# First attention: how four of eight steps mix values, and the turn back

**Profile.** One profiled execution on the slowest core, in us unless ns is written; L12 is line 12 of the kernel. 1 busy time (PEld: TensorE's weight loads), 2 busy tenths in 40 slices (PEclk: granted clock), 3 DMA queues, 4 the chain that ended last, 5 costly groups with the idle time before them and its releaser, 6 DMA issues.

```text
span 113.6 us, 2205 instructions
## 1 busy us (share of the span) xinstructions
PE 100.9 (89%) x824; PEld 64.7 (57%) x827; DVE 77.6 (68%) x169; ACT 66.9 (59%) x128; POOL 47.7 (42%) x75
## 2 busy tenths in 40 slices
PE   5998987999999999988879888899999999999810
PEld 2344546466767746464559665687888775324400
DVE  0001526597988445595679974589589999999981
ACT  5003653986686954946488558467476667577140
POOL 7500016899998499004352073030012350827300
PEclk9999999999999999999999999999999999999996
DMA  3999994000000000000000000000000000000004
GB/s 107 382 378 419 434 417 189 0 0 0 0 6 0 3 0 3 6 0 0 0 3 6 0 0 6 0 0 0 0 0 6 0 0 0 0 3 0 0 0 92
DMA packets 2826, 6.99 MB, mean 61 GB/s; under 512 B 1280, under 2 KB 1408, under 8 KB 2688
## 3 DMA queue, kind: packets, MB, share of 16 engines
q1 hardware_dynamic: 2272, 6.72, 15.3%
q10 hardware_dynamic: 544, 0.13, 0.5%
HBM read 6.59 MB, written 0.26 MB: 60 GB/s over the span
## 4 chain that ended last, share of the span: by engine, by line
PE 73%; DVE 11%; ACT 9%; issue 3%; POOL 1%; ACTq 0%; DVEq 0%; POOLq 0%
PE PS L717 9%; PE PS L718 9%; PE PS L725 7%; PE PS L399 5%; PE PS L332 4%; PE PS L410 4%; PE PS L366 4%; PE PS L314 4%; PE PS L584 3%; PE PS L356 3%; PE PS L424 3%; PE PS L733 2%; ACT shared_f L818 2%; DVE shifted L1276 1%; PE PS L381 1%
## 5 line engine op out<-in xcount | busy, mean ns | idle before, releaser
L717 PE MATMUL PS<-xf,up_hi 128*128 128x512 f32 x44 | 17.8, 405 | 0.2 <-DVE xf L1433 0.2
L718 PE MATMUL PS<-xf,up_lo 128*128 128x512 f32 x44 | 17.3, 394 | 0.0
L1485 DVE TENSOR_TENSOR shared_h<-PS,shared_f 128x512 f32<-128x512 f32 x22 | 15.0, 683 | 3.4 <-ACT shared_f L997 3.1
L997 ACT ACTIVATE shared_f<-PS 128x512 f32<-128x512 f32 x22 | 13.1, 596 | 6.4 <-PE PS L718 6.3
L804 ACT ACT_TABLE_LOAD x9 | 11.5, 1283 | 0.9 <-PEq L1702 0.7
L1274 DVE TENSOR_REDUCE top<-PS 128x8 f32<-128x512 f32 x12 | 8.3, 688 | 2.2 <-PE PS L399 1.9
L717 PEld LDWEIGHTS PS<-xf,up_hi 128*128 128x128 f32 x44 | 8.3, 188 | 2.2 <-issue 0.4
L718 PEld LDWEIGHTS PS<-xf,up_lo 128*128 128x128 f32 x44 | 8.3, 188 | 1.8
L1276 DVE TENSOR_TENSOR shifted<-PS,top 128x512 f32<-128x512 f32 x12 | 8.3, 691 | 0.4
L1095 POOL TENSOR_SCALAR up_w<-up_w,pack_a_sb 128x896 f32<-128x896 f32 (+1 forms) x3 | 8.0, 2671 | 0.0
L725 PE MATMUL PS<-shared_h,down_w 128*64 128x512 f32 x32 | 7.8, 605 | 0.0
(11 more groups left out here) (208 smaller groups left out, 214.2 us busy)
## 6 DMA issues: line engine op xcount, KB each, us to landing
shared_x<-x_dram SPq DMA_DIRECT2D x3, 512.0 KB, 7.1
up_w<-pack_d_dram SPq DMA_DIRECT2D x1, 1408.0 KB, 11.3
shared_x<-x_dram SPq DMA_DIRECT2D x2, 576.0 KB, 4.1
pack_c_sb<-pack_c_dram SPq DMA_DIRECT2D x1, 796.5 KB, 12.8
shared_x<-x_last_dram SPq DMA_DIRECT2D x2, 288.0 KB, 5.5
pack_b_sb<-pack_b_dram SPq DMA_DIRECT2D x1, 455.0 KB, 8.5
down_w<-pack_e_dram SPq DMA_DIRECT2D x1, 352.0 KB, 13.0
pack_a_sb<-pack_a_dram SPq DMA_DIRECT2D x1, 162.0 KB, 5.5
```

The lines of the kernel that those rows point to most:

```text
L717: mm(up, up_hi[:, at:at + P], moving, start=True, stop=False)
L718: mm(up, up_lo[:, at:at + P], moving, start=False, stop=True).then_inc(sem("up_mm"), 1)
L997: f(gate[:, n % UPBUF, :], PS[:, UP_BANKS[n % UPBUF][0], :], ACT.Silu).then_inc(sem("gated"), 1)
L1485: v.tensor_tensor(hh[:, ch, :, g * HC:(g + 1) * HC], PS[:, UP_BANKS[n % UPBUF][1], :].rearrange("q (s c) -> q s c", s=2), gate[:, n % UPBU ...
```

**Old kernel.**

| | before |
|---|---|
| time, median of 3 runs | 115.31 us (115.19 to 116.15) |
| span of the profiled execution | 113.6 us |
| mean granted TensorE clock | 0.992 |
| TensorE matmul busy | 100.9 us (89%) |
| TensorE weight load busy | 64.7 us (57%) |
| VectorE busy | 77.6 us (68%) |
| ScalarE busy | 66.9 us (59%) |
| chain that ended last | TensorE 73%, VectorE 11%, ScalarE 9%, issue 3% |

**Reference program.**

```python
q, k, v = ...                                  # (B=16, 8 heads, 1 window, 64 tokens, 8 features)
scores = jnp.einsum('bhwqd,bhwkd->bhwqk', q, k) * scale
attn = jax.nn.softmax(scores, axis=-1)
out = jnp.einsum('bhwqk,bhwkd->bhwqd', attn, v)
out = out.transpose(0, 2, 3, 1, 4).reshape(B, N, D)
return jnp.einsum('bnd,ed->bne', out, proj_w) + proj_b
```

**Patch.** The values tile `vo` moves into a part of `shared_h`, where each group of two heads has a band of 32 columns (18 of them used), and its clearing covers 2048 columns instead of 1152. In steps 0 to 3 the operands of the mix change places: a band of `vo` (128 x 32) is stationary and 64 columns of `probs` stream, and the four groups write four bands of 32 partitions of bank 4. The result stands with features on the partitions. So ScalarE copies the bank (128 x 512) to SBUF in its pass 4, TensorE turns it in four pieces (`mixed_to_tokens`, pass 6), and VectorE divides out of that in pass 6 (`divide_tokens1`) where it divided in pass 5. Steps 4 to 7 mix as before. `mixed_to_features` of the first half comes after the turn and the mix of pass 7, not ahead of them; its copy on ScalarE comes in pass 6, not 5; `project1(0)` comes after the last turn, not ahead of it.

```diff
@@ -27,6 +27,7 @@
 P = 128
 B, C, IMG, PATCH = 16, 3, 128, 16
 GRID = IMG // PATCH
+QUAD = 32
 N = GRID * GRID
 D = 64
 HALF = 64
@@ -153,7 +154,8 @@
         k_slots = shared_h[:, 0:W8 * SLOTS * N].rearrange("q (w h n) -> q w h n", w=W8, h=SLOTS)
         q_groups = sb("q_groups", [P, W8, 2, N])
 
-        vo = sb("vo", [P, 2, W8, 4, 2, HD + 1])
+        vo = shared_h[:, W8 * SLOTS * N:W8 * SLOTS * N + 2 * W8 * 4 * QUAD].rearrange("q (p w c k) -> q p w c k", p=2, w=W8, c=4)
+        mixed_sb = shared_h[:, 2 * W8 * SLOTS * N:2 * W8 * SLOTS * N + COLS]
         r1 = sb("r1", [P, W8, HEADS])
         top = sb("top", [P, 2, HEADS])
         shifted = sb("shifted", [P, 2, COLS])
@@ -247,7 +249,7 @@
 
         def vo_part(h2, p, g):
 
-            return vo[HALF * h2:HALF * h2 + HALF, p, 4 * g:4 * g + 4, :, h2, 0:HD]
+            return vo[HALF * h2:HALF * h2 + HALF, p, 4 * g:4 * g + 4, :, h2 * (HD + 1):h2 * (HD + 1) + HD]
 
         def vo3_part(h2, p, g):
             return vo3[HALF * h2:HALF * h2 + HALF, p, 4 * g:4 * g + 4, :, h2, 0:FHD]
@@ -416,14 +418,30 @@
                     pe.wait_ge(sem("v1_dve"), w // 4 + 1)
                 pe.wait_ge(sem("att1_probs"), w + 1)
                 wide = 2 * (HD + 1)
+                if w < 4:
+                    for s in range(2):
+                        p, tile = (w ^ s) % 2, (w % 4) // 2 * 2 + s
+                        for ch in range(4):
+                            col = (2 * s + ch % 2) * P + (ch // 2) * HALF
+                            t = mm(PS[QUAD * ch:QUAD * ch + QUAD, 4, (2 * tile + p) * HALF:(2 * tile + p + 1) * HALF],
+                                   vo[:, p, (w // 2) * 2 + s, ch, :], probs[:, w % 2, col:col + HALF], start=True, stop=True)
+                    t.then_inc(sem("att1_mixed"), 1)
+                    return
                 for ch in range(4):
                     for s in range(2):
                         of, to = w ^ s, HALF * ((w ^ s) % 2)
                         at = ((w % 4 // 2 * 2 + s) * 4 + ch) * wide
                         col = (2 * s + ch % 2) * P + (ch // 2) * HALF
                         t = mm(PS[to:to + HALF, 4 + w // 4, at:at + wide], probs[:, w % 2, col:col + HALF],
-                               vo[:, of % 2, (w // 2) * 2 + s, ch].rearrange("q e d -> q (e d)"), start=True, stop=True)
+                               vo[:, of % 2, (w // 2) * 2 + s, ch, 0:wide], start=True, stop=True)
                 t.then_inc(sem("att1_mixed"), 1)
+
+            def mixed_to_tokens():
+
+                pe.wait_ge(sem("att1_mixed_out"), 1)
+                for k in range(4):
+                    t = tp(PS[:, 4, k * P:(k + 1) * P], mixed_sb[:, k * P:(k + 1) * P], ident)
+                t.then_inc(sem("att1_mixed_turned"), 1)
 
             def mixed_to_features(name, bank, g):
 
@@ -477,10 +495,12 @@
             turn1(1)
             for w in range(3, W8):
                 scores1(w)
+                turn1(w - 1)
+                if w == 6:
+                    mixed_to_tokens()
+                mix1(w - 2)
                 if w == W8 - 1:
                     mixed_to_features("att1", BACK1_BANKS[0], 0)
-                turn1(w - 1)
-                mix1(w - 2)
 
             def open_scores2(g):
 
@@ -488,8 +508,8 @@
                     mm(PS[:, g, 0:HC].rearrange("q (w n) -> q w n", n=N), ident_r[:, :],
                        bias_parts[:, n].unsqueeze(1).to_broadcast([P, 4, N]), start=(n == 0), stop=(n == 1), skip_group_check=True)
 
+            turn1(W8 - 1)
             project1(0)
-            turn1(W8 - 1)
             mix1(W8 - 2)
             ffn_up("ffn2", h2, FFN2_UP_BANKS, 0)
             mix1(W8 - 1)
@@ -890,7 +910,10 @@
                     values1(1)
                 if w in (3, 4):
                     up_high(w - 3)
-                if w == W8 - 3:
+                if w == 4:
+                    act.wait_ge(sem("att1_mixed"), 4)
+                    f(mixed_sb[:, :], PS[:, 4, :], ACT.Copy).then_inc(sem("att1_mixed_out"), 1)
+                if w == W8 - 2:
                     attended_copy1(0)
                 if w == W8 - 2:
                     up_high(2)
@@ -1044,12 +1067,12 @@
             g_.memset(minus_half[:, :], -0.5)
             g_.memset(squares_eps[:, :, D:D + 1], EPS_RMS)
             g_.memset(v2[:, :, D:D + 1], 1.0)
-            g_.memset(vo[:, :, :, :, :, :], 0.0).then_inc(sem("vo_set"), 1)
+            g_.memset(vo[:, :, :, :, :], 0.0).then_inc(sem("vo_set"), 1)
 
             for h2_ in range(2):
 
                 pool.wait_ge(sem("vo_set"), h2_ + 1)
-                g_.memset(vo[HALF * h2_:HALF * h2_ + HALF, :, :, :, h2_, HD:HD + 1], 1.0).then_inc(sem("vo_set"), 1)
+                g_.memset(vo[HALF * h2_:HALF * h2_ + HALF, :, :, :, h2_ * (HD + 1) + HD:(h2_ + 1) * (HD + 1)], 1.0).then_inc(sem("vo_set"), 1)
 
             pool.wait_ge(sem("vo_set"), 3)
             g_.memset(vo3[:, :, :, :, :, :], 0.0).then_inc(sem("vo_set"), 1)
@@ -1288,6 +1311,16 @@
                                 rec.unsqueeze(3).to_broadcast([P, 4, heads, size]), ALU.mult)\
                     .then_inc(sem(name + "_divided"), 1)
 
+            def divide_tokens1():
+
+                ve.wait_ge(sem("att1_mixed_turned"), 1)
+                mix = PS[:, 4, :].rearrange("q (c k) -> q c k", k=QUAD)[:, :, 0:2 * (HD + 1)].rearrange("q c (e d) -> q c e d", e=2)
+                rec = r1[:, 0:4, :].rearrange("q w (c e) -> q (w c) e", e=2)
+                v.reciprocal(rec, mix[:, :, :, HD]).then_inc(sem("att1_recip"), 1)
+                ve.wait_ge(sem("att1_recip"), 1)
+                v.tensor_tensor(on[:, 0:4, :].rearrange("q w (c e d) -> q (w c) e d", e=2, d=HD), mix[:, :, :, 0:HD],
+                                rec.unsqueeze(3).to_broadcast([P, 16, 2, HD]), ALU.mult).then_inc(sem("att1_divided"), 1)
+
             ve.wait_ge(sem("pack_a_loaded"), 16)
             v.tensor_scalar(pos_b[:, :], a("pos"), a("ln_b"), None, ALU.add).then_inc(sem("biases_made"), 1)
             sum_squares("ln0", 0)
@@ -1318,8 +1351,8 @@
                     first_slots1(1, range(3))
                 if w == 3:
                     values1(1)
-                if w == 5:
-                    divide("att1", 4, 0, HEADS, HD)
+                if w == 6:
+                    divide_tokens1()
 
             def residual1(g):
                 bank, at = PROJECT_AT[g]
```

**Effect.** Run time went up by 0.9%.

| | before | after |
|---|---|---|
| time, median of 20 runs each | 115.29 us | 116.40 us |
| ratio after to before | | 1.009, 95% interval 1.0062 to 1.0118 |
| span of the profiled execution | 113.6 us | 116.0 us |
| mean granted TensorE clock | 0.992 | 0.985 |
| TensorE matmul busy | 100.9 us | 101.3 us |

What follows compares the result with a forecast made beforehand. TensorE was taken to bound the kernel where the change acts. The eighth exponential, at 37.5 + 0.4 + 0.85 = 38.75 us against 37.80, would come about 0.95 us later with all behind it: 116.2 us, range 115.4 to 117.1.

Steps and rivals of the forecast that it cites:

- The sum for the eighth exponential: End of the changed steps on ScalarE: 37.5 + 0.4 + 0.85 = 38.75 us against 37.80, about 0.95 us later.
- the larger term is ScalarE's order: ScalarE's pass 6: attended copy (0.4 us) and third up_high (0.9) now precede the eighth exponential, ending near 38.7 us.
- The eighth turn and the projection hide under that wait: TensorE, end of the half: both were to fit inside the eighth exponential's delay of about 0.95 us.
- The copy's wait: ScalarE's pass 4: the new copy, behind the second up_high, ends about 0.2 us after TensorE wants it.
- The turns, 0.59 us: TensorE's chain: four added turns of the copied mix result cost 0.59 us.
- The mixes: TensorE, steps 0 to 3: a mix takes 0.50 us for 0.58; about 0.15 us comes back.
- VectorE follows closely: Reason for the small yield of faster mixes: VectorE's shift comes closely behind on the chain; about 0.15 us returns.
- The way to the other side: Steps 0 to 3: bands wholly side by side, mix about 0.25 us, paying for turns and copy: 114.9 us; no chance given.
- The larger clearing of `vo`: Early in the kernel: clearing more columns of the values tile was said to be hidden, with no cost.

**Why the prediction was right or wrong.**

**The main cause.** The changed kernel is 0.9% slower (116.40 for 115.29 us) because the new form puts a copy on ScalarE and four turns on TensorE's path, and the copy stands behind a rounding of expert weights in ScalarE's queue, so that TensorE waits. The whole loss lies in one stretch of the profiled execution, from VectorE's row maximum of step 4 to the back turn of the second half of the attention: 11.01 us before, 12.02 us after. With the copy put ahead of the rounding, nothing else changed, this stretch was 0.66 us shorter, and the timed kernel took 0.9992 of the time before (0.9954 to 1.003). With three of the four turns left out as well it was 0.28 us shorter again, and 0.07 us remained. With the mixes alone changed, without copy, turns and moved orders, it was 0.28 us shorter than before the change. So the account is -0.28 (mixes) + 0.35 (one turn and the moved orders) + 0.28 (three turns) + 0.66 (the wait for the copy) = +1.01 us. The 0.35 us is what is left over and was not measured by itself.

**The total was forecast well: 116.2 us for 116.40, slower by 0.9 us for 1.0.** The sum for the eighth exponential came out too. It put the copy of the attended half at 37.5 us, 0.4 us from there to the third weight rounding and 0.85 us from there to the exponential, 38.75 in all. On the clock of the kernel before (all times 1.37 us earlier) the copy started at 37.69, the rounding 0.28 us later and the exponential 0.84 us after that, at 38.81. Part of this was luck. The 37.5 us holds a wait for the new copy that was put at 0.2 us and was worth 0.66, and yet it was only 0.19 us off; it was not broken down, so what made up for the wait can't be said in full. The larger yield of the mixes (0.28 us for 0.15) is a part.

**The step that failed: "the larger term is ScalarE's order".** The prediction held that the loss comes from the new order on ScalarE, with the copy of the attended half and the third weight rounding ahead of the eighth exponential, which did come 1.01 us later. With all three moved orders put back the stretch became only 0.20 us shorter, of 1.01. And with the third rounding alone moved to an idle place on ScalarE, the exponential came 0.47 us earlier, the Gelu 0.16 us, and the back turn that ends the stretch not at all (12.02 us in both kernels). So 0.54 of the exponential's 1.01 us came from what TensorE had taken on before, and the other 0.47 us set nothing by itself. The larger terms were the wait for the new copy and the turns.

**"The eighth turn and the projection hide under that wait": with nothing to spare.** Projection, residual (0.48 us), `ffn_up` (1.14 us), the last mix and the opening of the next scores filled TensorE's queue up to `ffn_down`, at 42.92 us. That is 0.73 us after the Gelu's start, as before the change, so both paths end together. The prediction followed ScalarE alone to the end and did not add up this second path. Before the change it was nearly as long: its last group ended 0.13 us before `ffn_down` took the Gelu's result.

**The copy's wait, said to be 0.2 us: undersized.** TensorE's idle time shows 0.43 us, and taking the wait away gave 0.66 us. The mechanism, the copy behind the second rounding, was the one named; this term and the turns were counted in the time of the attended half, but not seen as the main cost.

**The turns, 0.59 us: right**, from the time of any other four turns, and in series: three of them less gave 0.34 us back with the wait in place.

**The mixes: the size of one was off, the yield less so.** One was put at 0.50 us and took 0.36, for 0.58 before, so 0.88 us of TensorE's time was saved in four. Of these 0.15 us was expected back and 0.28 us came. The first saving went into the wait for `q_groups`, a copy of queries on ScalarE (0.40 us for 0.18 before), and most of the next two into VectorE's subtraction of step 4, for which TensorE waited 0.29 us. This was the reason given (VectorE follows closely). The way to the other side, a mix of 0.25 us that pays for all, failed at both points: 0.36 us, and a saving that VectorE swallows. The larger clearing of `vo` was said to be hidden, and it was: the kernel with the mixes alone changed has it too and took 0.9994 of the time before (0.9964 to 1.0023).

**How a banded mix came to 0.36 us, and the way out of PSUM.** Sixteen instructions of 64 columns took 0.36 us, 22 ns each. In this kernel 128 columns more in a stream cost 105 ns (402 ns for 256 columns, 297 ns for 128), so 64 columns alone would be about 52 ns, an estimate: neighbouring bands overlap. The Trainium skill, TensorEngine Tiling (Array Packing), under Key Properties, states that different tiles can load weights and multiply in parallel. The trace agrees, with 22 ns for about 52. The Trainium skill says on the same page, under PSUM Bottleneck, that tiling speeds up TensorE but not the way out of PSUM. The trace agrees as far as it goes: the copy out of PSUM took 0.59 us, as long as an exponential of the same size. What it cost hung on its place in the queue: behind the rounding 0.66 us, more than the 0.28 us that the four faster mixes returned, and ahead of it TensorE did not wait for it.

**What to carry to other kernels.**

When a faster form of a product leaves its result turned, count the turns in full on the engine that bounds the stage, the copy by when it can end, and the saving only up to the next wait: 0.88 us saved was worth 0.28 us here. An engine that is idle for two fifths of the time (ScalarE was busy for 67.2 of 116.0 us) still delays what stands behind a long instruction in its queue; put a copy that the bounding engine waits for ahead of work that nobody wants yet (0.66 us here, for the swap of a copy and a rounding). And when a delay is followed to the end, follow every path that meets there: with one rounding moved, ScalarE's exponential came 0.47 us earlier and nothing was won, since TensorE's queue ended at the same moment as ScalarE's path.

**What the runs showed that was not expected.**

Four turns of 128 x 128 take 0.59 us, but a further turn in a row costs only 0.11 us: one turn took 0.25 us up to the next group. So leaving out three of four gives 0.34 and not 0.44 us.

VectorE's three writes of key slots (128x256 each), in the middle of these steps, took 0.88 us in the kernel before and 0.92 in the changed one, 0.88 with one turn and the copy first, but 1.04 to 1.27 us in four others and 2.41 us in the profiled execution with the copy first and all four turns (116.89 us, where the median of that kernel is 115.81). There one of them took 1.13 us, where such a write takes 0.34 us at best, and for it the first mark came 5.33 us after the copy of `q_groups` began, for 4.41 us in every other kernel. That kernel differs from the changed one only behind this place, so the stretch ahead of the first mark says nothing of its edit, and the mark is set behind it. GpSimd was scaling the expert weights all the while, in every one of these runs. Whether the two get in each other's way was not tried.
